# Plain float32 for the last two output products of a second attention, scales issued ahead of the cross weights, and experts over four banks

**Profile.** How to read it: one execution, slowest core, us unless ns; L and a number is a source line. 1 busy time by engine, 2 the same in 40 slices (tenths; PEclk the granted TensorE clock), 3 DMA queues, 4 the chain that set the end, 5 groups by cost and what they waited for, 6 DMA issues and landing times.

```text
span 761.9 us, 10136 instructions; the slowest of 8 cores (754.8 to 761.9 us)
## 1 busy us (share of the span) xinstructions
PE 670.5 (88%) x3771; PEld 562.8 (74%) x3771; DVE 460.5 (60%) x857; ACT 345.2 (45%) x736; POOL 281.1 (37%) x232
## 2 busy tenths in 40 slices
PE   4698898999999999999976999979998989799564
PEld 1687687888888888888865767768887888579241
DVE  6567636677767686777773685325443489486222
ACT  3455435566656565656551333435663556311000
POOL 2397514244433343334440575011344355510000
PEclk9799899999999999999997899989999999999786
DMA  7355500211111111111111442026224182439300
GB/s 213 136 181 177 165 1 0 111 57 57 55 56 56 56 56 56 56 56 56 56 47 64 163 168 82 30 111 221 111 111 151 59 283 116 194 125 319 152 0 7
DMA packets 15120, 79.48 MB, mean 104 GB/s; under 512 B 2272, under 2 KB 2400, under 8 KB 7904
## 3 DMA queue, kind: packets, MB, share of 16 engines
q1 hardware_dynamic: 15072, 78.84, 29.9%
HBM read 78.70 MB, written 0.13 MB: 103 GB/s over the span
## 4 chain that ended last, share of the span: by engine, by line
PE 61%; DVE 16%; issue 8%; ACT 6%; DMA 5%; POOL 4%; POOLq 0%; ACTq 0%; SPq 0%; DVEq 0%
PE banks L700 16%; PE banks L702 16%; PE banks L701 16%; PE banks L893 6%; DMA scale<-in_scale_w 3%; PE banks L851 2%; DVE top L1342 2%; POOL w_B_lo L1502 2%; ACT w_A_hi L1081 2%; DVE w_C_lo L1321 1%; PE banks L926 1%; DVE w_dn_lo L1321 1%; DVE PT_lo L1210 1%; PE banks L975 1%; ACT w_B_hi L1081 1%
## 5 line engine op out<-in xcount | busy, mean ns | idle before, releaser
L1502 POOL TENSOR_TENSOR w_B_lo<-raw_B,w_B_hi 128x320 fp32r<-128x320 f32 (+3 forms) x55 | 98.8, 1803 | 107.7 <-ACT w_B_hi L1081 107.7
L1552 POOL TENSOR_SCALAR prob<-prob,rinv 128x768 f32<-128x768 f32 x80 | 73.2, 918 | 97.6 <-DVE rinv L1352 97.5
L1502 POOL TENSOR_TENSOR w_A_lo<-raw_A,w_A_hi 128x320 fp32r<-128x320 f32 (+3 forms) x41 | 62.9, 1533 | 97.5 <-ACT w_A_hi L1081 97.4
L1210 DVE TENSOR_TENSOR PT_lo<-banks,PT_hi 128x384 fp32r<-128x384 f32 x160 | 81.1, 548 | 5.3 <-ACT PT_hi L1163 5.2
L893 PE MATMUL banks<-ident,prob 128*128 128x128 f32 x480 | 69.0, 280 | 17.2 <-DVE PT_lo L1210 11.3
L1163 ACT ACTIVATE PT_hi<-banks 128x384 fp32r<-128x384 f32 x160 | 69.7, 488 | 21.3 <-PE banks L893 21.0
L1156 ACT ACTIVATE prob<-banks,nbias 128x768 f32<-128x768 f32 x64 | 58.0, 906 | 46.8 <-DVE nbias L1347 46.8
L1342 DVE TENSOR_REDUCE top<-banks 128x1 f32<-128x768 f32 x80 | 75.4, 943 | 1.3 <-PE banks L702 1.2
L893 PEld LDWEIGHTS banks<-ident,prob 128*128 128x128 f32 x480 | 54.3, 142 | 23.3 <-POOL prob L1552 12.5
L1081 ACT ACTIVATE w_B_hi<-raw_B 128x512 fp32r<-128x512 f32 (+2 forms) x55 | 50.3, 930 | 20.5 <-PE banks L702 16.8
L700 PE MATMUL banks<-KX_hi,QX_hi 128*128 128x512 f32 (+1 forms) x160 | 56.3, 352 | 0.0
(11 more groups left out here) (254 smaller groups left out, 1674.9 us busy)
## 6 DMA issues: line engine op xcount, KB each, us to landing
raw_B<-in_w_o SPq DMA_DIRECT2D x16, 1024.0 KB, 6.0
raw_A<-in_w_q SPq DMA_DIRECT2D x12, 1024.0 KB, 6.0
scale<-in_scale_w SPq DMA_DIRECT2D x6, 1024.0 KB, 8.4
raw_A<-in_w_ex SPq DMA_DIRECT2D x4, 1024.0 KB, 6.0
raw_B<-in_w_ex SPq DMA_DIRECT2D x4, 1024.0 KB, 6.4
raw_A<-in_w_gu SPq DMA_DIRECT2D x6, 512.0 KB, 4.2
raw_C<-in_w_k SPq DMA_DIRECT2D x3, 1024.0 KB, 8.0
raw_Q<-in_w_q SPq DMA_DIRECT2D x3, 1024.0 KB, 9.7
```

The costliest lines, as they stand in the source:

```text
L1210: tt_(dst, src, f32(hi_), ALU.subtract).then_inc(sem(done), 1)
L1502: return nc.gpsimd.tensor_tensor(dst, src, f32(hi_), ALU.subtract)
L1552: nc.gpsimd.tensor_scalar(p[:, :], p[:, :], rinv[:, u % 4:u % 4 + 1], 1.0, ALU.mult, ALU.mult)\
```

**Old kernel.**

| what | value |
|---|---|
| time, median of 3 runs | 765.42 us (764.66 to 773.36) |
| the profiled execution's own time | 763.86 us |
| its span on the slowest core | 761.9 us |
| TensorE busy | 670.5 us (88%) |
| VectorE busy | 460.5 us (60%) |
| ScalarE busy | 345.2 us (45%) |
| GpSimd busy | 281.1 us (37%) |
| chain that ended last, by engine | PE 61%, DVE 16%, issue 8%, ACT 6%, DMA 5%, POOL 4% |
| DMA moved | 79.48 MB, mean 104 GB/s |

**Reference program.**

```python
# block 3: top-2 of 8 experts
logits = x @ gate_w
topv, topi = top_k(logits, 2); w_e = one_hot(topi) * softmax(topv)
x = x_ + einsum('bsh,eho,bse->bso', x, expert_w, w_e)
# block 4: 32 heads of 128, 8 key/value heads, normalised queries and keys
hidden = concat([context, latents])
probs = softmax(rms_norm(q) @ rms_norm(k).T / sqrt(128))
x = x_ + (probs @ v).reshape(b, q_len, 4096) @ Wo
# block 5: weights packed as 4-bit numbers, one scale for 64 of them
h = silu(x @ W1.T) * (x @ W3.T);  x = x_ + h @ W2.T      # hidden width 1376
# block 6
Q = text @ Wq.T + bq; K = features @ Wk.T + bk;  x = x_ + softmax(Q K.T / sqrt(512)) @ features
```

**Change tried.** In attention2 the output weights of the last two groups are no longer split. Their products (`Wp`, and the second half of `fold4`) are plain float32 matmuls of the raw weights with a float32 copy of the heads' output, held twice over its 128 columns (`OXP`, made by `PP`). The last group's weights go to a new slot E, issued two groups earlier; the last product and the fold accumulate in one bank, and the layer norm reads that bank. `DM` and `SC` steps of ffn2 move up within attention2, and the third packed buffer moves in memory. The loads of the cross block's queries and rows go behind the last scales. In the experts block each product writes one of the four Y banks, the first expert's products come ahead of the gate, and the next expert's products are issued behind the sums of the one before.

```diff
@@ experts_steps
-    out = [("begin",), *turned(3), *[("gate", tt) for tt in range(TT)], *split(loads[1])]
+    out = [("begin",), *turned(3), *split(loads[1], 2), *[("E", 0, tt) for tt in range(TT)], *[("gate", tt) for tt in range(TT)]]
     for e in range(EXPERTS - 1):
         out += [("W", loads[n]) for n in (e + 3,) if n < len(loads)]
-        out += [("E", e, tt) for tt in range(TT)] + split(loads[e + 2])
+        out += [("EX", e, tt) for tt in range(TT)] + split(loads[e + 2], 2)
+        out += [("E", e + 1, tt) for tt in range(TT)]
         out += [*([("W", keys)] if e == 0 else []), *(split(keys, 4)[2 * e - 2:2 * e] if e else [])]
-    return out + followed(4, [[("E", EXPERTS - 1, tt)] for tt in range(TT)])
+    return out + followed(4, [[("EX", EXPERTS - 1, tt)] for tt in range(TT)])
@@ attention2_steps
-           ("W", queries(1)), ("W", second_k), ("KT", 0), ("V", CT, 0), *split(second_k, 2), ("W", ("C", "w_v4", 1)), ("QT", 0), ("W", ("B", "w_o4", 0)),
+           ("W", queries(1)), ("W", second_k), ("QT", 0), ("W", ("B", "w_o4", 0)), ("KT", 0), ("V", CT, 0), *split(second_k, 2), ("W", ("C", "w_v4", 1)),
...
+    plain = n_kv - 2
...
-        b = of_output(g)
+        b = of_output(g) if g < plain else []
-        brought = {half - 1: [("PK", 0), ("SC", 0), ("PK", 1), ("SC", 1), ("PK", 2)], half + 1: [("SC", 2), ("PK", 3)], half + 2: [("SC", 3), ("PK", 4)]}.get(g, [])
+        brought = {half - 1: [("PK", 0), ("SC", 0), ("PK", 1), ("SC", 1)], half + 1: [("PK", 2), ("SC", 2), ("W", ("E", "w_o4", n_kv - 1)), ("PK", 3)],
+                   half + 2: [("SC", 3), ("PK", 4)]}.get(g, [])
         if g == n_kv - 1:
-            out += [("T", 2 * g), ("Wo", g - 1), *b[0:2], ("T", 2 * g + 1), *b[2:], ("ck", 1), *scaled(2), ("SC", 4), ("PK", 5), ("PV", g), ("ck", 2),
-                    ("DS", 3), ("Wo", g)]
+            out += [("T", 2 * g), ("DM", 2, 0), ("Wp", g - 1), ("T", 2 * g + 1), ("DM", 2, 1), ("SC", 4), ("PK", 5), ("ck", 1),
+                    ("PP", g), ("DS", 3), ("PK", 6), ("DM", 3, 0), ("ck", 2), ("DM", 3, 1), ("SC", 5), ("fold4",)]
             continue
-        out += [..., *([("DM", g - half - 1, 1)] if g > half else []), *r0, *r1,
+        out += [..., *(scaled(g - half - 1) if g > half else []), *r0, *r1,
...
-                *([("DM", g - half, 0)] if half <= g < half + 2 else []), *([("ck", 0)] if g == half + 2 else []),
-                ..., ("PV", g), *brought, *fill(g), ...]
-    return out + followed(5, [[("fold4",)]]) + [("ck", 3)]
+                *([("ck", 0)] if g == half + 2 else []),
+                ..., ("PV" if g < plain else "PP", g), *brought, *fill(g), ...]
+    return out + followed(5, [[]]) + [("ck", 3)]
@@ ffn2_steps
-    out = [("begin",), *scaled(3), ("SC", 5), ("PK", 6), ("xT", 5),
-           *dequantised(4), ("SC", 6), ("PK", 7), *dequantised(5), ("SC", 7), ("PK", 8), ("GT", 0), ("W", queries), ("W", rows),
-           *dequantised(6), ("SC", 8), ("PK", 9), *dequantised(7), ("SC", 9), ("GT", 1),
+    out = [("begin",), ("xT", 5), *dequantised(4), ("SC", 6), ("PK", 7), *dequantised(5), ("SC", 7), ("PK", 8), ("GT", 0),
+           *dequantised(6), ("SC", 8), ("PK", 9), *dequantised(7), ("SC", 9), ("GT", 1), ("W", queries), ("W", rows),
            *dequantised(8), *dequantised(9), ("GT", 2), *[("D2", kind) for kind in range(4)]]
@@ TensorE
+                elif k == "Wp":
+                    pe.wait_ge(sem("g_done"), heads_out[0])
+                    pe.wait_ge(sem("dma_B"), landed["w_o4", step[1]])
+                    g = bank_g()
+                    summed[0] = c.at("g_done", 1)
+                    for h in range(4):
+                        m = nc.tensor.matmul(g, OXP[:, h, :], raw["B"][:, h * D:h * D + D], start=h == 0, stop=h == 3)
+                    m.then_inc(sem("g_full"), 1)
                 elif k == "fold4":
-                    pe.wait_ge(sem("g_done"), c.at("g_done"))
                     pe.wait_ge(sem("folds"), 1)
+                    pe.wait_ge(sem("g_done"), summed[0])
                     g = bank_g()
-                    nc.tensor.matmul(g, both[:, :], acc4, start=True, stop=True).then_inc(sem("g_full"), 1)
+                    nc.tensor.matmul(g, both[:, :], acc4, start=True, stop=False)
+                    pe.wait_ge(sem("g_done"), heads_out[0])
+                    pe.wait_ge(sem("dma_E"), 16)
+                    for h in range(4):
+                        m = nc.tensor.matmul(g, OXP[:, h, :], raw["E"][:, h * D:h * D + D], start=False, stop=h == 3)
+                    m.then_inc(sem("g_full"), 1)
...
-                    g = bank_g()
+                    if e == 0:
+                        pe.wait_ge(sem("t_done"), c.at("t_done"))
+                    if e >= 2:
+                        pe.wait_ge(sem("e_done"), TT * (e - 2) + tt + 1)
                     for kt in range(KT):
-                        m = mm3(g, over(H, ...), over(w_, ...), kt == 0, kt == KT - 1)
+                        m = mm3(Y[(TT * e + tt) % 4], over(H, ...), over(w_, ...), kt == 0, kt == KT - 1)
@@ VectorE
+                elif k == "PP":
+                    g = G[c.even("g_full")][:, 0:OWN4].rearrange("p (h n) -> p h n", n=OWN)
+                    nc.vector.tensor_copy(both_halves(OXP[:, :, :]), twice(g)).then_inc(sem("g_done"), 1)
+                elif k == "Wp":
+                    tt_(acc4[0:OWN], G[c.even("g_full")][0:OWN], acc4[0:OWN], ALU.add).then_inc(sem("g_done"), 1)
```

More of the change, by code:

```diff
@@ L164, in adds @@
         return {"g_full": 1, "g_done": 1, "hi": 1}
-    if k in ("Wo", "E", "gate", "qmm", "ck", "cq", "cpv", "rl", "rm", "fold4"):
+    if k in ("Wo", "Wp", "PP", "gate", "qmm", "ck", "cq", "cpv", "rl", "rm", "fold4"):
         return {"g_full": 1, "g_done": 1}
@@ L180, in adds @@
         return {"g_full": 1, "g_done": 1, "silu": 1, "hi": 1, "inner": 1}
+    if k == "E":
+        return {"e_full": 1}
+    if k == "EX":
+        return {"e_done": 1}
     if k == "GT":
@@ L368, in attention2_steps @@
         if g == n_kv - 1:
-            out += [("T", 2 * g), ("Wo", g - 1), *b[0:2], ("T", 2 * g + 1), *b[2:], ("ck", 1), *scaled(2), ("SC", 4), ("PK", 5), ("PV", g), ("ck", 2),
-                    ("DS", 3), ("Wo", g)]
+            out += [("T", 2 * g), ("DM", 2, 0), ("Wp", g - 1), ("T", 2 * g + 1), ("DM", 2, 1), ("SC", 4), ("PK", 5), ("ck", 1),
+                    ("PP", g), ("DS", 3), ("PK", 6), ("DM", 3, 0), ("ck", 2), ("DM", 3, 1), ("SC", 5), ("fold4",)]
             continue
-        out += [("T", 2 * g), *of("QN", g + 1), *s0, ("T", 2 * g + 1), *s1, *x0, *x1, *([("DM", g - half - 1, 1)] if g > half else []), *r0, *r1,
-                *([("Wo", g - 1)] if g else []), *of("KT", g + 2), *b, ("W", ("B", "w_o4", g + 1)), *([("DS", g - half)] if g >= half else []),
+        out += [("T", 2 * g), *of("QN", g + 1), *s0, ("T", 2 * g + 1), *s1, *x0, *x1, *(scaled(g - half - 1) if g > half else []), *r0, *r1,
+                *([("Wo", g - 1)] if g else []), *of("KT", g + 2), *(second[2:] if g == 2 else []), *b, *([("W", ("B", "w_o4", g + 1))] if g < plain else []),
+                *([("DS", g - half)] if g >= half else []),
@@ L375, in attention2_steps @@
                 *of("QT", g + 2), *of_queries(g + 4), *(keys[2 * (g - half):2 * (g - half) + 2] if g >= half else []),
-                *([("DM", g - half, 0)] if half <= g < half + 2 else []), *([("ck", 0)] if g == half + 2 else []),
-                *([*second[2:], ("W", ("C", "w_xk", 0))] if g == 2 else []), ("PV", g), *brought, *fill(g), *(second[0:2] if g == 1 else [])]
-    return out + followed(5, [[("fold4",)]]) + [("ck", 3)]
+                *([("ck", 0)] if g == half + 2 else []),
+                *([("W", ("C", "w_xk", 0))] if g == 2 else []), ("PV" if g < plain else "PP", g), *brought, *fill(g), *(second[0:2] if g == 1 else [])]
@@ L519, in build_program @@
             k_r = [sb(scope, f"k_r{i}", [P, 4]) for i in range(2)]
+            OXP = sb(scope, "OXP", [P, 4, 2 * OWN])
             q_sq = sb(scope, "q_sq", [P, OWN4])
@@ L528, in build_program @@
             dq7 = sb(scope, "dq7", [P, 3 * D])
-            pk = [sb(scope, f"pk{i}", [P, 3 * D], I32) for i in range(BUFFERS)]
+            pk = [sb(scope, f"pk{i}", [P, 3 * D], I32) for i in range(2)]
             scales = [sb(scope, f"scale{i}", [P, SLOT]) for i in range(2)]
             KC = sb(scope, "KC", [P, KT, SC])
+            with ExitStack() as beside:
+                sb(beside, "under_E", [P, SLOT // 2])
+                raw["E"] = sb(beside, "raw_E", [P, SLOT])
+            pk.append(sb(scope, "pk2", [P, 3 * D], I32))
             dq9 = sb(scope, "dq9", [P, 3 * D])
@@ L653, in do @@
                         sp.wait_ge(sem("g_full"), c.at("g_full"))
+                    if slot == "E":
+                        sp.wait_ge(sem("t_full"), c.at("t_full"))
                     if c.any("lo_" + slot):
@@ L714, in _ @@
             keys_done, queries_done = {}, {}
-            keys_turned, turned_at, heads_out, dequantised, landed = {}, {}, {}, {}, {}
```

(43 more changed lines are left out.)

**Estimate beforehand.** The prediction took waits for low parts at attention2's tail, scales in ffn2 and the gate's time in the experts as what could shrink: about 6, 9 and 3 us, 18 off 765.4, so 747 us, range 738 to 757.

**After the run.** Run time went down by 3.9%.

The changed kernel takes 735.10 us (median) against 765.04 us before; the ratio is 0.9607, with a 95% interval from 0.9584 to 0.9630. The profiled execution took 735.77 us, and its span on the slowest core is 734.0 us, against 763.86 and 761.9 before. TensorE is busy 663.9 us of it, 6.6 us less than before; the other 21.3 us of the span came out of its waits.

The account below looks back on a forecast made before the run.

Parts of the forecast that it names:

- the change acts in three places: Whole kernel: gains come from attention2's tail (about 6 us), ffn2 (about 9) and the experts (about 3), 18 us together.
- ffn2, forecast 9 us less: ffn2: three waits for scales, 6.25, 7.58 and 12.39 us, shrink with earlier scales and later cross loads; about 9 us less.
- only the 8.4 us idle and little more: ffn2: TensorE was busy 33.37 of 41.80 us, so of 26 us of waits little beyond 8.4 us idle can return.
- The tail, forecast 6 us less: End of attention2: 4.66 us of low parts and a similar second wait go, 3.4 us of matmul time come; about 6 less.
- The experts, forecast 3 us less: Experts: first products fill the gate's time, a stretch at clock 0.71 and 9.21 us busy of 13.80; about 3 us less.
- fill the time of the gate: Experts: the first products run in the gate's stretch, 9.21 us busy of 13.80; worth about 3 us.
- The strongest rival: attention2: colliding loads hold VectorE up to 12.39 us, ffn2 gives nothing back; about 772 us; chance of slower 0.04.

**Why the prediction was right in its direction and too small.**

The forecast was 747 us, the sum of three terms, 18 us; 30 us were measured (735.1 us).

**The step that failed is "the change acts in three places".** It priced the tail of attention2, ffn2 and the experts, and gave attention2 ahead of its tail, here called its body, nothing, though the diff moves three steps there. The largest part of the gain lies in this body: with medians over the cores it fell from 167.4 to 156.3 us, 11.1 us. This is shown from both sides. With the three moves of order taken back in the changed kernel the body took 169.4 us and the kernel 746.3 us, 0.9737 of the kernel before instead of 0.9607; with these moves made alone in the kernel before, the body took 156.5 us and the kernel 753.7 us, where the kernel before, run beside it, took 767.3. Without the body, the three terms that were priced measured 20.2 us together, close to the 18 forecast.

Each move removes a wait of TensorE that stood in the trace before, and part of the gain is the clock behind these waits. That each move brought its stretch's gain is read from where the stretches changed; the third move alone was also tried by itself.

- The first query product, whose operands are there, now runs while VectorE finishes the normalised keys that the first key transpose needs. TensorE waited 2.5 us for these keys. A wait of 1.6 us at the next step stays (1.8 us after), but the matmuls behind it ran at the lower clock before (a granted clock of 0.74 over 10 us) and at full clock after. The stretch fell by 3.8 us.
- The second half of the second value weights is split ahead of the output weights. TensorE waited 2.7 us for GpSimd's low part of it; the stretch fell by 3.0 us.
- The scale multiply of a chunk stood on VectorE ahead of the low parts of the turned (transposed) probabilities, and took 3.06 us there, since GpSimd ran low parts at the same time. Behind the next group's maxima, with GpSimd idle, two such multiplies take 2.35 us, and TensorE waits for neither. The two groups fell by 4.3 us, of which 1.9 us, on the slowest core, is less busy time at a higher clock. With this move alone taken back they took the 29.5 us of the kernel before again, but the kernel, 738.2 us, was 0.9599 of the kernel before, no more than the changed kernel's 0.9607: the total does not confirm what the stretch shows.

**ffn2, forecast 9 us less: measured 10.5.** The size is nearly right. The forecast named two reasons, two scales issued earlier and two cross loads moved behind the last scales, and gave neither a price. With the two cross loads alone put back ahead of the last scales, 8.3 of the 10.5 us were gone and the changed kernel took 742.3 us: the last scales then landed 13.98 us after their issue instead of 7.49. Two loads of 1024 KB in 6.5 us are 323 GB/s, about what the queues moved over the whole tail of attention2 after the change (320 GB/s). So here the two megabytes ahead in the queue were paid by the scales behind them. The Trainium skill, "DMA: Bandwidth & Descriptors", section "Queues, rings and completion order", says that each DMA engine consumes the descriptors of a queue in ring order; the 13.98 against 7.49 us agree. The bound "only the 8.4 us idle and little more" was a little too tight because of the clock: the 8.37 us wait also left TensorE at 1.2 GHz, 5.46 us for six records against 2.81 after.

**The tail, forecast 6 us less: measured 5.4.** The size is right, the terms under it are not, so part of this is luck. The forecast let 4.66 us of GpSimd's low parts and a similar wait for the second split go, and 3.4 us of longer matmuls come. On the slowest core TensorE's own wait for the low parts of the seventh group's weights was 2.92 us, and it did not wait for those of the eighth: its other long wait was 2.55 us for the turned probabilities of the eighth group, which the forecast did not name. The plain products took 3.70 and 3.43 us, less than the 4.6 forecast; the 2.91 us of the rounded one that they were compared with had run partly at the lower clock (0.68), and one at full clock takes 1.87. All in all TensorE's time without work fell by 5.1 us and its busy time by 0.5, since the clock stayed up. With the weights split again the tail was 6.7 us longer and the kernel took 739.8 us, so the tail's gain hangs on the plain products, with the loads and splits that they change.

**The experts, forecast 3 us less: measured 4.3.** With the experts as before in the changed kernel the stretch was 65.3 us again; the kernel, 741.9 us, is not clearly told from the changed one (0.9626 against 0.9607). That the first products "fill the time of the gate" is right only in part. The gate's 24 matmuls took 5.1 us ahead of the products, at the lower clock, and take 2.6 us behind them; but the first products now run at the lower clock in their place, and the clock falls once more behind the gate. In sum TensorE's busy time fell by 1.6 us on the slowest core. Its waits fell by 2.2 us: those for VectorE's sums, which the two banks caused, were 2.5 us in four pieces before and are gone after. The order and the banks were not tried apart.

The strongest rival was 772 us: loads collide, VectorE is held up as long as a scale takes to land, 12.39 us, and ffn2 gives nothing back. A small part came true. The third packed load is now issued at 630.85 and lands 7.85 us later, VectorE waits 2.22 us for it, and TensorE 1.6 us for the heads' output behind it, the one long wait left in the tail; ffn2 gave its 10.5 us all the same.

**What to carry to other kernels.**

When a diff moves steps as well as replacing them, look up for each move what TensorE waited for at the old place, even where nobody says that it matters: here the moves were worth 11.1 us, and the named change at the tail 5.4. Look at the granted clock behind such a wait too: part of its price lies there. Put a long VectorE operation from SBUF to SBUF where GpSimd is idle and nothing behind it in VectorE's order is awaited. In one DMA queue, order loads by when they are needed: 2 MB that nobody needed yet cost 8.3 us of ffn2.

**What the hardware showed unexpectedly.**

- VectorE and GpSimd stretch each other. A multiply of 128x1024 from SBUF took 3.06 us beside GpSimd's low parts and 1.18 us alone (two in 2.35); a pair of shifts of 128x1024 took 3.60 us in one place and 5.29 us in another beside them, and 1.30 us alone; GpSimd's own low part of 128x1024 took 3.35 us beside the multiply and 2.39 us without. The times add up as if one of the two waits until the other's instruction ends: the multiply ended 1.07 us after GpSimd's pair, and GpSimd's next ended 2.23 us after the multiply. The Trainium skill, "SBUF — State Buffer", section "Who interferes with whom", says that a VectorE instruction with two SBUF inputs contends with a GpSimd instruction that reads SBUF; the rows of the multiply agree. The shifts have one SBUF input, and for them the rows stand alone.
- The same wait of TensorE is not always the same price. A wait of about 3 us ahead of the second value weights left the granted clock at 1.00 on all eight cores before the change. With the three moves taken back in the changed kernel the same wait was followed by a stretch at 0.66 on core 4, and the clock from the second to the third output product was 0.87 on all eight cores; that stretch took 2.7 us more, for the same instructions. Why it fell in one kernel and not in the other stays open.
- The clock stayed low through the gate. Before the change TensorE ran the gate's 24 matmuls without a gap from 413.71 to 418.82 and the expert products from there on, and the granted clock was 0.50 until about 424. After the change it ran the expert products from 415.53, and the clock was at 1.00 again by 420.
